# Cross attention with scores in 64-column tiles, two score banks, and maxima four tiles at a time

### What does this kernel compute?

```python
# per batch b: q is (16 heads * 100 tokens, 64) once w_kc_kv and the rope are folded in, ctx is (1444, 64)
scores = q @ ctx.T                                   # (1600, 1444)
weights = exp(scores - rowmax) / sum(exp(scores - rowmax))
att = weights @ ctx                                  # (1600, 64)
x = x + att_of_heads @ (w_kc_kv^T Wo)                # (100, 256)
```

### What does the change do?

1. Scores: each product of a 128-column stationary tile becomes two of 64 columns, which write partitions 0 to 63 and 64 to 127 of the same bank. Only banks 0 and 1 are used. A bank's products wait for the exponential of the step before in that bank.
2. Exponentials: one of 400 columns for each bank instead of one of 800 columns.
3. Order: step by step, the scores of step u+1 and then the weighted sum of step u, instead of groups of two.
4. Maxima: ten quads (four products in banks 4 to 7, one reduction) every second step, instead of twenty pairs. Before the first step two quads stand ahead for the next batch instead of five pairs.
5. The weighted sum moves to bank 2, sums and output to bank 3, and the places of the sums, reciprocals, normalisation and turned maxima are renamed to steps. GpSimd's adds are as before.

```diff
@@ -1053,29 +1053,16 @@
 Q = H * S
 QT = (Q + P - 1) // P
 STEPS = 2 * LT
-GROUPS_OF_TWO = STEPS // 2
 SLOTS = 8
 ADDS = LT - 1
 CHUNKS = 4
-TOP_PAIRS = (QT * len(TOP_AT) + 1) // 2
-EARLY_PAIRS = 5
-NO_TOPS = ((2, 0), (3, 0), (8, 0), (9, 0))
-TURN = 9
-SUM_OF_LAST, SUM_OF_FIRST = 1, 7
-OUTPUT = 5
-
-
-def tops_slots():
-
-    order = [(g, x) for g in range(GROUPS_OF_TWO) for x in range(2) if (g, x) not in NO_TOPS]
-    late = [slot for slot in order if slot[0] < TURN]
-    early = [slot for slot in order if slot[0] >= TURN]
-    table = {slot: (1, EARLY_PAIRS + n) for n, slot in enumerate(late)}
-    table.update({slot: (2, n) for n, slot in enumerate(early)})
-    return table
-
-
-TOPS_SLOTS = tops_slots()
+TOP_TILES = QT * len(TOP_AT)
+QUADS = (TOP_TILES + 3) // 4
+EARLY = 2
+TOPS_STEPS = {1: (1, 2), 3: (1, 3), 5: (1, 4), 7: (1, 5), 9: (1, 6), 11: (1, 7), 13: (1, 8), 15: (1, 9), 21: (2, 0), 23: (2, 1)}
+TURN, OUTPUT = 17, 9
+SUM_OF_LAST, SUM_OF_FIRST = 3, 15
+PV, SUMS, TOPS = 2, 3, 4
 
 
 def cross_attention(k, name):
@@ -1117,14 +1104,12 @@
 
         def tops_before(b):
 
-            return QT + TOP_PAIRS * (b - 1)
-
-        def tops_in(b, g, x):
-
-            if (g, x) in TOPS_SLOTS:
-                ahead, p = TOPS_SLOTS[g, x]
-                if b + ahead < B:
-                    return [(b + ahead, p)]
+            return QT + QUADS * (b - 1)
+
+        def tops_in(b, s):
+
+            if s in TOPS_STEPS and b + TOPS_STEPS[s][0] < B:
+                return [(b + TOPS_STEPS[s][0], TOPS_STEPS[s][1])]
             return []
 
         with nc.Block() as block:
@@ -1141,7 +1126,7 @@
                 def gather(v, n):
 
                     u, to = LT * v + n + 1, total_w[:, v % 2, :]
-                    pool.wait_ge(sem["exped"], u + 1)
+                    pool.wait_ge(sem["exped"], 2 * u + 2)
                     if n == 0:
                         if v >= 2:
                             pool.wait_ge(sem["summed"], v - 1)
@@ -1172,13 +1157,13 @@
                         ins = top_of(0, 3 * t + c, 3 * (t % 2) + c, c % 2)
                     ins.then_inc(sem["tops"], 1)
 
-                def top_pair(b, p):
+                def top_quad(b, p):
 
                     pe.wait_ge(sem["tops_used"], tops_before(b) + p)
                     if p == 0:
                         pe.wait_ge(sem["shifted"], b)
-                    for n in range(2 * p, min(2 * p + 2, QT * len(TOP_AT))):
-                        ins = top_of(b, n, 6 + n % 2, n % 2)
+                    for n in range(4 * p, min(4 * p + 4, TOP_TILES)):
+                        ins = top_of(b, n, TOPS + n % 4, n % 2)
                     ins.then_inc(sem["tops"], 1)
 
                 def turn_tops(b):
@@ -1187,28 +1172,28 @@
                     pe.transpose(k.banks[0:QT, 7, 0:P], top[:, :], k.ident[:, :]).then_inc(sem["turned"], 1)
 
                 def scores(u):
+
                     b, s = u // STEPS, u % STEPS
-                    half, at, bank = s // LT, b * L + s % LT * P, 2 * (s % 2)
-                    if u >= 2:
-                        pe.wait_ge(sem["exped"], u - 1)
+                    half, at = s // LT, b * L + s % LT * P
                     if s == 0:
                         pe.wait_ge(sem["shift_in"], 32 * b + 32)
                     for c in range(2):
-                        pe.matmul(k.banks[:, bank + c, 0:NT], k.kv_hl[:, at:at + P], queries(k.q_hh, b, half, c),
-                                  start=True, stop=False)
-                    for c in range(2):
-                        ins = pe.matmul(k.banks[:, bank + c, 0:NT], k.kv_h1[:, at:at + P], queries(k.q_l, b, half, c),
-                                        start=False, stop=True)
-                    ins.then_inc(sem["scored"], 1)
+                        if u >= 1:
+                            pe.wait_ge(sem["exped"], 2 * (u - 1) + c + 1)
+                        for n, (keys, q) in enumerate(((k.kv_hl, k.q_hh), (k.kv_h1, k.q_l))):
+                            for o in range(0, P, DL):
+                                ins = pe.matmul(k.banks[o:o + DL, c, 0:NT], keys[:, at + o:at + o + DL],
+                                                queries(q, b, half, c), start=n == 0, stop=n == 1)
+                        ins.then_inc(sem["scored"], 1)
 
                 def weigh(u):
                     b, t = u // STEPS, u % LT
                     weights = weights_of(u)
-                    pe.wait_ge(sem["exped"], u + 1)
+                    pe.wait_ge(sem["exped"], 2 * u + 2)
                     if t == 0 and u >= LT:
                         pe.wait_ge(sem["raw"], u // LT)
                     for c in range(2):
-                        ins = pe.matmul(k.banks[DL * c:DL * (c + 1), 4, 0:NT], k.kv_tok[:, b, t, :],
+                        ins = pe.matmul(k.banks[DL * c:DL * (c + 1), PV, 0:NT], k.kv_tok[:, b, t, :],
                                         weights[:, c * NT:(c + 1) * NT], start=t == 0, stop=t == LT - 1)
                     ins.then_inc(sem["weighted"], 1)
@@ -1221,7 +1206,7 @@
                     elif b >= 1:
                         pe.wait_ge(sem["added"], b)
                     for c in range(2):
-                        ins = pe.matmul(k.banks[DL * c:DL * (c + 1), 5, 0:NT], k.ones64[:, :],
+                        ins = pe.matmul(k.banks[DL * c:DL * (c + 1), SUMS, 0:NT], k.ones64[:, :],
                                         total_w[:, u % 2, c * NT:(c + 1) * NT], start=True, stop=True)
                     ins.then_inc(sem["summed"], 1)
@@ -1229,37 +1214,32 @@
 
                     pe.wait_ge(sem["normed"], 2 * b + 2)
                     for n in range(PAIRS):
-                        ins = pe.matmul(k.banks[0:S, 5, 0:D], att[:, n // 4, (n % 4) * S:(n % 4 + 1) * S],
+                        ins = pe.matmul(k.banks[0:S, SUMS, 0:D], att[:, n // 4, (n % 4) * S:(n % 4 + 1) * S],
                                         k.wvo[:, n, :], start=n == 0, stop=n == PAIRS - 1)
                     ins.then_inc(sem["out"], 1)
 
                 for t in range(QT):
                     first_tops(t)
                 turn_tops(0)
-                for p in range(EARLY_PAIRS):
-                    top_pair(1, p)
+                for p in range(EARLY):
+                    top_quad(1, p)
                 scores(0)
-                scores(1)
                 for b in range(B):
-                    for g in range(GROUPS_OF_TWO):
-                        u = STEPS * b + 2 * g
-                        if u + 2 < STEPS * B:
-                            scores(u + 2)
-                            scores(u + 3)
-                        if g == TURN and b + 1 < B:
+                    for s in range(STEPS):
+                        u = STEPS * b + s
+                        if u + 1 < STEPS * B:
+                            scores(u + 1)
+                        weigh(u)
+                        if s == SUM_OF_LAST and b >= 1:
+                            total(b - 1, 1)
+                        if s == OUTPUT and b >= 1:
+                            output(b - 1)
+                        if s == SUM_OF_FIRST:
+                            total(b, 0)
+                        if s == TURN and b + 1 < B:
                             turn_tops(b + 1)
-                        if g == OUTPUT and b >= 1:
-                            output(b - 1)
-                        for job in tops_in(b, g, 0):
-                            top_pair(*job)
-                        weigh(u)
-                        weigh(u + 1)
-                        if g == SUM_OF_LAST and b >= 1:
-                            total(b - 1, 1)
-                        if g == SUM_OF_FIRST:
-                            total(b, 0)
-                        for job in tops_in(b, g, 1):
-                            top_pair(*job)
+                        for job in tops_in(b, s):
+                            top_quad(*job)
                 total(B - 1, 1)
                 output(B - 1)
@@ -1270,24 +1250,25 @@
 
                 def exponentials(u):
                     s = u % STEPS
-                    m, bank = P if s % LT < LT - 1 else L_LAST, 2 * (s % 2)
-                    act.wait_ge(sem["scored"], u + 1)
+                    m = P if s % LT < LT - 1 else L_LAST
                     if u >= SLOTS:
                         act.wait_ge(sem["weighted"], u - SLOTS + 1)
                         act.wait_ge(sem["gathered"], gathered_after(u - SLOTS))
-                    act.activation(weights_of(u)[0:m, :].rearrange("p (c n) -> p c n", c=2),
-                                   k.banks[0:m, bank:bank + 2, 0:NT], ACT.Exp).then_inc(sem["exped"], 1)
+                    for c in range(2):
+                        act.wait_ge(sem["scored"], 2 * u + c + 1)
+                        act.activation(weights_of(u)[0:m, c * NT:(c + 1) * NT], k.banks[0:m, c, 0:NT], ACT.Exp)\
+                           .then_inc(sem["exped"], 1)
 
                 def empty(v):
 
```

(59 more changed lines are left out.)

### Where does the old version spend its time?

The page is one execution under the profiler, slowest core; times in us unless marked ns, Lnnn a source line. Parts: engine busy times, 40 slices in busy tenths (PEclk is TensorE's granted clock), DMA queues, the critical chain, the costliest instruction groups (busy, mean ns, idle before and its releaser), DMA issues. The chain is left out here.

```text
span 2812.6 us, 39069 instructions
## 1 busy us (share of the span) xinstructions
PE 2386.6 (85%) x13510; PEld 1201.8 (43%) x13510; DVE 1734.2 (62%) x2665; ACT 1108.1 (39%) x1890; POOL 1392.6 (50%) x774
## 2 busy tenths in 40 slices
PE   2787999996998989799998698989799997672778
PEld 2453344443555556244443354555244443331444
DVE  5656666643666767666662565867666661559565
ACT  2345444442444433244443343433244443333343
POOL 4340799893000554398888000554498986024320
PEclk9967999997999989799999699989799998785779
DMA  2011000001221011000000121021000000201011
GB/s 67 16 52 55 1 1 1 1 1 33 65 61 51 4 55 53 1 1 1 1 1 1 50 62 42 1 68 40 1 1 1 1 1 17 59 22 21 16 33 47
DMA packets 70390, 70.73 MB, mean 25 GB/s; under 512 B 34134, under 2 KB 51634, under 8 KB 69782
## 3 DMA queue, kind: packets, MB, share of 16 engines
q1 hardware_dynamic: 70238, 68.73, 8.6%
HBM read 65.86 MB, written 2.69 MB: 24 GB/s over the span
## 5 line engine op out<-in xcount | busy, mean ns | idle before, releaser
L1151 POOL TENSOR_TENSOR L_xattn_total_w<-L_xattn_total_w,L_xattn_pr 128x800 f32<-128x800 f32 x432 | 812.7, 1881 | 98.8 <-ACT L_xattn_pr L1278 38.9
L1306 DVE TENSOR_REDUCE L_xattn_top<-banks 128x2 f32<-128x964 f32 (+1 forms) x420 | 477.3, 1136 | 356.3 <-PE banks L1164 351.6
L1278 ACT ACTIVATE L_xattn_pr<-banks 128x800 f32<-128x800 f32 x528 | 416.5, 835 | 584.0 <-PE banks L1200 583.8
L1211 PE MATMUL banks<-L_xattn_pr,kv_tok 128*64 128x400 f32 x2112 | 417.5, 513 | 0.0
L1197 PE MATMUL banks<-L_xattn_q_hh,kv_hl 128*128 128x400 f16 x1152 | 295.1, 338 | 0.0
L1200 PE MATMUL banks<-L_xattn_q_l,kv_h 128*128 128x400 f16 x1152 | 291.6, 335 | 0.0
L401 POOL MEMSET L_attn_v<- 100x4096 f32 x3 | 10.5, 3516 | 494.8 <-POOLq L120 285.4
L1164 PE MATMUL banks<-kv_hl,L_xattn_q_hh 64*128 64x482 f16 x498 | 197.6, 414 | 48.5 <-DVE L_xattn_top L1300 20.5
L1561 PE MATMUL banks<-L_ffn_src_h,L_ffn_gu_h 128*128 128x400 f16 x584 | 198.0, 339 | 14.5 <-DVE L_ffn_src_l L1710 14.4
L1329 DVE RECIPROCAL banks<-banks 128x100 f32<-128x100 f32 x192 | 134.8, 752 | 108.3 <-PE banks L1224 108.3
L1211 PEld LDWEIGHTS banks<-L_xattn_pr,kv_tok 128*64 128x64 f32 x2112 | 126.1, 136 | 167.6 <-issue 113.8
(11 more groups left out here) (265 smaller groups left out, 4360.1 us busy)
## 6 DMA issues: line engine op xcount, KB each, us to landing
L_ffn_gu<-in_L_ffn_gu SPq DMA_DIRECT2D x73, 256.0 KB, 2.6
L_xattn_raw<-in_L_xattn_raw SPq DMA_DIRECT2D x32, 384.0 KB, 3.0
L_ffn_dn<-in_L_ffn_dn SPq DMA_DIRECT2D x65, 128.0 KB, 2.0
L_xattn_raw<-in_L_xattn_raw SPq DMA_DIRECT2D x16, 288.0 KB, 2.7
L_xattn_rkr<-in_L_xattn_rkr SPq DMA_DIRECT2D x48, 64.0 KB, 3.0
ctx_raw<-in_ctx SPq DMA_DIRECT2D x8, 352.0 KB
L_xattn_kct<-in_L_xattn_kct SPq DMA_DIRECT2D x16, 96.0 KB, 2.7
L_attn_wo<-in_L_attn_wo SPq DMA_DIRECT2D x4, 256.0 KB, 4.2
```

The costliest lines, as they stand in the source:

```text
L1151: ins = pool.tensor_tensor(to, to, weights_of(u), ALU.add)
L1211: ins = pe.matmul(k.banks[DL * c:DL * (c + 1), 4, 0:NT], k.kv_tok[:, b, t, :], weights[:, c * NT:(c + 1) * NT], start=t == 0, stop=t == LT ...
L1278: act.activation(weights_of(u)[0:m, :].rearrange("p (c n) -> p c n", c=2), k.banks[0:m, bank:bank + 2, 0:NT], ACT.Exp).then_inc(sem["exped ...
L1306: dve.tensor_reduce(top3[:, 2 * p:2 * p + n], k.banks[:, 6:6 + n, 0:TOP], X, ALU.max)\
```

### What were the times without the change?

| | value |
|---|---|
| measured, median of 3 | 2818.75 us (2810.31 to 2819.74) |
| profiled execution, own time | 2815.14 us |
| its span | 2812.6 us |
| PE busy | 2386.6 us (85%) |
| VectorE busy | 1734.2 us (62%) |
| GpSimd busy | 1392.6 us (50%) |
| ScalarE busy | 1108.1 us (39%) |

### What was expected?

TensorE was taken to bound the steady cross attention, with GpSimd taking over after the change. 31 us from shorter batches and perhaps 2 us a layer from early maxima were summed as about -36 us, giving 2783 us, between 2762 and 2830.

### Faster or slower?

Run time went down by 1.5%.

The changed kernel took 2774.09 us (median of 4; 2767.96 to 2779.45) against 2814.53 us (median of 4) for the kernel before: ratio 0.9853, 95% interval 0.9829 to 0.9877. It is faster by about 40 us, or 1.5%, clear of the noise. The ratios in this document are those on record; they can differ by 0.2% from the quotient of the two medians. The profiled execution's own time is 2777.92 us.

The account below looks back on a forecast made before the run.

Parts of the forecast that it names:

- TensorE bounds the steady part before: Steady part of cross attention: TensorE sets the pace, about 131 steps in 250 us, 1.91 us a step, 45.8 us a batch.
- Two 64-column products take the place of one 128-column product: Score products on TensorE: two 64-column ones expected to replace one, as f32 column halves run at once (eight in 1.56 us).
- The loss at a change of tile shape goes away, and a change between f16 and f32 in one shape costs nothing: TensorE's scores: two steps fall from 1.46 to 1.34 us; if f16/f32 switches remain, the kernel ends near 2820 us.
- Two steps go from 3.47 to 3.24 us, a batch from 45.8 to 43.3 us: TensorE's group without the total, 3.47 us, becomes 1.34 + 1.39 + about 0.51 for a quad = 3.24 us.
- GpSimd then takes over at 44.3 us, so seven batches of a layer get 1.5 us shorter each and not 2.5, 10.5 us a layer: GpSimd's dependent adds, 2.03 us apart, give 22.1 us a half and limit the gain: 7 batches x 3 layers x 1.5 = 31 us.
- ScalarE, at 1.0 us a step, stays behind: Exponentials on ScalarE: an estimated 1.0 us a step, so it does not set the pace.
- Fewer maxima ahead of the first step give 2 us a layer: Ahead of each layer's first step: fewer maxima there save perhaps 2 us a layer.
- The terms on record: Whole kernel: 31 us from shorter batches and perhaps 2 us a layer from fewer early maxima, stated as about -36 us.
- The strongest way to slower: TensorE's f16 pairs not fully at once, or issue-bound: 0.25 us a pair, 0.33 us more a step, about 2900 us; slower 0.18.

### Why was the prediction right in sign and size, and where its steps were off?

The main cause of the 40 us: TensorE bounded the body of the three cross attentions, and it lost time each time the shape of its stationary tile changed. Before, most groups of two steps had four such changes: scores (128 rows x 128 columns), two products of maxima (64x128), weighted sums (128x64), two products of maxima again. The change gives scores and weighted sums one shape (128x64) and makes the maxima four at a time, ten times a batch instead of twenty, so that two changes are left in two steps: 3.33 us instead of 3.58. TensorE's need fell from 46.5 to 44.0 us a batch. With the 128-column scores put back, everything else as changed, the kernel took 2858.07 us, which is 84 us more than the changed kernel. With the maxima made two at a time again it took 2805.35 us, 31 us more. Each part is needed, and neither alone gives the gain: the maxima in fours need four banks, so the scores are left with two and change place with the weighted sums at every step, and only the common shape makes that free. A second cause is a shorter wait for VectorE ahead of the first step of each layer: 11.5 us of the 44.3 us by which the cross attentions became shorter in the profiled executions.

- *TensorE bounds the steady part before.* Right. It was busy in all of 232.70 us of five batches, and with GpSimd's adds cut from 800 to 400 columns in the kernel before, a batch stayed at 46.53 us.
- *Two 64-column products take the place of one 128-column product.* Right. The two of a pair start together, and the next pair 0.17 us later, in f16 as the weighted sums had shown it in f32. TensorE was given 2304 more matmuls and its busy time fell by 48 us. The Trainium skill (TensorEngine Tiling (Array Packing), Key Properties) says that different tiles can load weights and multiply in parallel; the trace agrees, as a pair's two loads of 0.11 us run at once too.
- *The loss at a change of tile shape goes away, and a change between f16 and f32 in one shape costs nothing.* Right between scores and weighted sums: 0.17 us from the last score to the weighted sum and 0.67 us from there to the next score, no more than the products' own spacing. With 128-column scores it was 0.26 and 0.83 us, that is 0.09 and 0.16 us for the two switches. The Trainium skill (TensorEngine Tiling (Array Packing), Key Properties) says that a change of tiling mode, and not of the tile alone, drains the engine; the trace agrees in that time is lost at these switches and none between the two tiles of one shape. Around the maxima a loss stays: a weighted sum takes 0.77 us ahead of them and not 0.67.
- *Two steps go from 3.47 to 3.24 us, a batch from 45.8 to 43.3 us.* The difference was right and both ends were too low. Two steps took 3.58 us before. The 3.47 us came from taking a sum of weights at 0.77 us off a longer group, and 0.10 us of these are the change to the shape of the maxima, which a group without that sum pays too. After, two steps take 3.33 us and not 3.24, mostly for the same 0.10 us. The two slips cancel in the difference. A batch measured 46.5 us before and 44.0 us for TensorE alone after. The 45.8 us came from counting exponentials over 250 us which took in part of the layer's last batch, which has no maxima to make.
- *GpSimd then takes over at 44.3 us, so seven batches of a layer get 1.5 us shorter each and not 2.5, 10.5 us a layer.* The pace was right, the gain and the count were mis-sized. A batch got 2.2 us shorter (46.5 to 44.3), because it had been longer than assumed. But only five batches of a layer gained. By the starts of GpSimd's adds in layer 0, the first two batches took 88.8 us before and 88.7 us after: there GpSimd had run at nearly its own pace already. The next five took 232.4 us before and 221.4 us after. So it was 11.1 us a layer against 10.5 us predicted, and that these agree is luck. And GpSimd isn't clearly the slower engine: with its adds cut to half their columns, a batch took 44.0 us. The two engines stand within 0.3 us of each other.
- *ScalarE, at 1.0 us a step, stays behind.* Right: two exponentials of 0.50 us a step, 112.62 us busy in 221.64 us.
- *Fewer maxima ahead of the first step give 2 us a layer.* Too small: 3.8 us, 11.5 us in all. Before, each pair stood there 1.84 us from the next, as it waited for VectorE's reduction, where a pair between steps costs 0.31 us. Five pairs took 7.89 us, two lots of four take 4.16 us.
- *Not predicted:* the stages between the cross attentions took 7.2 us longer in the profiled execution, with the same instructions. In them TensorE's busy time is 1240.9 us against 1233.4 us, and the mean granted clock is 0.90 against 0.91 behind layer 1. That points to longer spells at the lower of the two clock levels, but it isn't settled. It isn't tied to the new scores: these stages take 1581.4 us in the profiled execution of the kernel before, 1588.5 us in that of the changed kernel, and 1590.1 us in that of the kernel before with the halved adds.

The terms on record, 31 us and three times 2 us, add up to 37 us and not to the 36 us stated. That this is near the measured 40 us is partly luck: the gain in the cross attentions was 44.3 us in the profiled executions, and 7 us were lost in stages that nobody counted. The strongest way to slower, f16 pairs that do not run at once, didn't come about; by its own terms (0.33 us a step on TensorE, 24 steps, 21 batches) it would have given some 2925 us and not 2900.

### What carries over to other kernels?

Where TensorE is busy without a gap, look at the starts of its matmuls and not at their busy time: a spacing longer than the products' own at each change of tile shape is time to be had, by giving neighbouring stages one shape and by doing the odd-shaped work in fewer, larger lots. Here one without the other gave little or nothing. Before taking a period from a count over a stretch, check that the stretch holds only whole, like periods, and look which of them the engine really limits: here it was five of eight batches. When the new period comes close to that of a second engine, cut that engine's work in both kernels: here the change is worth 71.5 us where GpSimd's adds are halved and 40 us with the full adds, and most of the difference lies in the last batch of each layer.

### What did the runs show of the hardware?

Weight loads of the 64-column tiles took 107 to 109 ns each in f16, no less than those of 128 columns (98 ns), but both of a pair ran at once under products that were still running, and the products kept their spacing of 0.17 us. Changing from 128x128 to 128x64 tiles cost 0.09 us and changing back 0.16 us; from 128x64 to the 64x128 tiles of the maxima it was 0.10 us. GpSimd's dependent adds of 800 columns took 1.88 us but started 2.03 us apart: at 93% busy (206.70 of 221.64 us) that engine was at its own pace. The changed kernel's last total took 1.60 us after TensorE had stood idle 11.05 us, and 0.89 us where it had waited 0.22 us; from 641.90 to 643.60 us the granted clock was 0.50, the lower of its two levels (1.2 and not 2.4 GHz). In the kernel before, the last total took 1.60 us too, after 7.63 us of idling and at the same clock.
